# Second expert layer with the sub-tile outside and the chunks inside, and two steps of the pause moved

### What is the reference?

```python
h = h + attn(layernorm(h))                 # (128, 48, 256)
x = layernorm(h)
gate = x @ W_gate                          # 8 experts, the best 2 kept
mask = softmax(where(gate >= kth, gate, -inf))
hid = relu(x @ W1[e] + b1[e])              # 256 -> 1024
y = hid @ W2[e] + b2[e]                    # 1024 -> 256
h = h + (y * mask).mean over the 8 experts
```

### What does the change do?

The second layer of the loop over tiles goes through all chunks of the first sub-tile and then through all of the second; the last matmul of a pair of chunks in the second sub-tile signals that the pair was used. The parts of the second layer in the pause keep their order. In the pause GpSimd's split of expert 1's w2 stands ahead of the adds of the early rows, and VectorE makes the low part of the next x before the last pair of the early tile and not behind it.

```diff
--- before.py
+++ after.py
@@ -587,6 +587,7 @@
 
             meta_from_next(EARLY)
             meta_use(EARLY)
+            split_next(1, 1)
             pool.wait_ge(stored, 16 * GROUPS)
             pool.wait_ge(zero_out, 16)
             for t in range(EARLY - 1):
@@ -597,7 +598,6 @@
                     add_rows(y_early[t][:, s, :], ids_e[:, t, s:s + 1], s)
             meta_from_next(EARLY + 1)
             scatter_ids(EARLY)
-            split_next(1, 1)
 
             def expert(e, k, another, another_pair):
                 t0 = tile_of(pool, e)
@@ -1237,9 +1237,10 @@
             dve.wait_ge(stored, 16 * GROUPS)
             dve.wait_ge(x2_ready, STEPS)
             dve_split_w1(dve, 1, 1)
-            for q in range(HC // 2):
+            for q in range(HC // 2 - 1):
                 dve_pair(dve, 3, q, SUB)
             dve_low_x(dve, 5)
+            dve_pair(dve, 3, HC // 2 - 1, SUB)
             dve_y_early(dve, 2)
             dve.wait_ge(b2_in, 16)
 
@@ -1423,6 +1424,21 @@
                         last.then_inc(y_done, SUB // subs)
                 if c < HC - 1 and c % 2 == 1:
                     last.then_inc(pair_used, 1)
+
+        def pe_second_by_sub(pe, after, k, subs):
+
+            for s in range(subs):
+                for c in range(HC):
+                    if s == 0 and c % 2 == 0:
+                        pe.wait_ge(hl_ready, HC // 2 * after + c // 2 + 1)
+                    nc.tensor.matmul(bank_y[s][:], hh[:, c, P * s:P * s + P], w2hl[k][:, c, :],
+                                     start=(c == 0), stop=False)
+                    last = nc.tensor.matmul(bank_y[s][:, 0:D], hl[:, c, P * s:P * s + P], w2hl[k][:, c, 0:D],
+                                            start=False, stop=(c == HC - 1))
+                    if c == HC - 1:
+                        last.then_inc(y_done, SUB // subs)
+                    elif s == subs - 1 and c % 2 == 1:
+                        last.then_inc(pair_used, 1)
 
         def pe_y_free(pe, after, subs):
             for s in range(subs):
@@ -1580,7 +1596,7 @@
 
             def second(after, e, k, subs):
                 pe_y_free(pe, after, subs)
-                pe_second(pe, after, k, subs, range(HC))
+                pe_second_by_sub(pe, after, k, subs)
 
             each_expert(pe, first, second, lambda e, k: None)
 
```

### What does the profiler show before the change?

How to read it: one execution, slowest core, us unless ns; L and a number is a source line. 1 busy time by engine, 2 the same in 40 slices (tenths; PEclk the granted TensorE clock), 3 DMA queues, 4 the chain that set the end, 5 groups by cost and what they waited for, 6 DMA issues and landing times. The chain is left out here.

```text
span 846.3 us, 19353 instructions
## 1 busy us (share of the span) xinstructions
PE 818.7 (97%) x5484; PEld 738.1 (87%) x5485; DVE 560.9 (66%) x1338; ACT 381.9 (45%) x929; POOL 381.9 (45%) x455
## 2 busy tenths in 40 slices
PE   8999999999998899999999999999999999999994
PEld 6777788787898899998999999999999999999993
DVE  0777888898686577558755965485569558665553
ACT  0234767776545254434344533444353445334440
POOL 1232377777667245335333543364236335423333
PEclk9999999999999899999999999999999999999998
DMA  8606333344434533532362236323523631333322
GB/s 325 295 1 197 143 136 135 111 151 147 159 130 77 151 52 48 134 59 50 50 162 38 38 50 162 50 31 54 154 50 50 162 49 27 50 51 52 48 35 31
DMA packets 53579, 82.46 MB, mean 97 GB/s; under 512 B 5440, under 2 KB 44704, under 8 KB 53152
## 3 DMA queue, kind: packets, MB, share of 16 engines
q1 hardware_dynamic: 33584, 55.17, 19.5%
q0 software_dynamic: 19584, 26.67, 18.4%
q10 hardware_dynamic: 368, 0.10, 0.0%
HBM read 45.46 MB, written 36.47 MB: 97 GB/s over the span
## 5 line engine op out<-in xcount | busy, mean ns | idle before, releaser
L1418 PE MATMUL bank<-w2hl,hh 128*128 128x512 f32 x800 | 287.4, 401 | 3.5 <-DVE y L1017 3.4
L565 POOL DMA_INDIRECT out<-y,meta_i x98 | 158.9, 1621 | 246.4 <-DVE y L1024 225.3
L1403 PE MATMUL bank<-xh,w1h 128*128 128x256 f32 (+1 forms) x832 | 235.7, 283 | 5.5 <-issue 2.4
L1403 PE MATMUL bank<-xh,w1l 128*128 128x256 f32 (+1 forms) x832 | 234.8, 282 | 0.0
L1403 PE MATMUL bank<-xl,w1h 128*128 128x256 f32 (+1 forms) x832 | 234.8, 282 | 0.0
L712 ACT ACTIVATE hid<-bank,b_s 128x256 f32<-128x256 f32 (+1 forms) x416 | 170.8, 463 | 133.4 <-PE bank L1403 126.5
L1420 PE MATMUL bank<-w2hl,hl 128*128 128x256 f32 x800 | 225.2, 281 | 0.0
L1418 PEld LDWEIGHTS bank<-w2hl,hh 128*128 128x128 f32 x800 | 151.4, 189 | 36.8 <-DVE hl L1010 2.5
L1403 PEld LDWEIGHTS bank<-xh,w1h 128*128 128x128 f32 x832 | 159.4, 192 | 9.1 <-issue 6.1
L1403 PEld LDWEIGHTS bank<-xh,w1l 128*128 128x128 f32 x832 | 159.5, 192 | 0.0
L1403 PEld LDWEIGHTS bank<-xl,w1h 128*128 128x128 f32 x832 | 159.4, 192 | 0.0
(11 more groups left out here) (160 smaller groups left out, 1005.0 us busy)
## 6 DMA issues: line engine op xcount, KB each, us to landing
raw<-in_w SPq DMA_DIRECT2D x16, 1024.0 KB
xe<-expert_lists SPq DMA_DIRECT2D x53, 265.0 KB, 2.7
out<-h_all SPq DMA_DIRECT2D x12, 512.0 KB
h_all<-in_txt SPq DMA_DIRECT2D x2, 2048.0 KB, 16.0
px<-in_xp SPq DMA_DIRECT2D x5, 768.0 KB, 9.4
expert_lists<-pad SPq DMA_DIRECT2D x12, 265.0 KB, 3.1
out<-y,meta_i POOLq DMA_INDIRECT x98, 3.8
raw<-in_xp SPq DMA_DIRECT2D x2, 768.0 KB, 13.4
```

Source lines behind the costliest of these rows:

```text
L565: nc.gpsimd.indirect_dma_start(out=out, out_offset=bass.IndirectOffsetOnAxis(ap=ids, axis=0), in_=source, in_offset=None, bounds_check=TOK ...
L1403: last = nc.tensor.matmul(bank[:, TILE * (c % 2):TILE * (c % 2) + n], w[:, d, P * c:P * c + P], x[:, d, 0:n], start=(d == 0 and i == 0), s ...
L1418: nc.tensor.matmul(bank_y[s][:], hh[:, c, P * s:P * s + P], w2hl[k][:, c, :], start=(c == 0), stop=False)
```

### How fast was the old version?

| | |
|---|---|
| median of 3 runs | 849.18 us |
| the profiled execution | 849.74 us, span 846.3 us |
| TensorE busy | 818.7 us (97%) |
| VectorE busy | 560.9 us (66%) |
| ScalarE, GpSimd busy | 381.9 us (45%), 381.9 us (45%) |
| L1418, second layer, hh (512 columns) | 800 matmuls, 401 ns mean; idle before 3.5 us, of it 3.4 for the drain L1017 |
| L1420, second layer, hl (256 columns) | 800 matmuls, 281 ns mean |
| L1008, L1010, VectorE's hh and hl of a pair | medians near 0.43 and 0.69 us; the longest L1010 5.139 us |
| L1017, L1024, drain and bias, one sub-tile | 476 and 477 ns |
| waits of TensorE from 300 us on | 3.4 us for the drain, 2.4 us issue |

### What was predicted before the run?

The prediction took the tile loop to be bound by TensorE, busy 97% of the span. With +8 us from drain waits in the loop and net -2 us in the pause, it forecast 855.0 us, range 845.0 to 862.0.

### Faster or slower?

Run time went up by 0.89%.

The kernel after takes 858.56 us (median of 4 runs, 856.02 to 860.09) against 849.78 us for the kernel before in the same session; the ratio is 1.0089, with a 95% interval of 1.0045 to 1.0132. It is slower by about 8.8 us. The profiled execution took 856.02 us, span 854.2 us, 7.9 us longer than the span of before (846.3 us).

What follows compares the result with a forecast made beforehand.

Steps and rivals of the forecast that it cites:

- the matmuls cost the same: Loop's second layer: the change leaves every matmul in place, so the steady part can hardly gain; no separate size.
- an ordinary tile hides the late release: Loop, ordinary tile: the drain ends about 4.1 us after the layer, hidden by 6.2 us of next first layer and transposes.
- The wait per expert: Loop, at GpSimd's w2 split: one to two more pairs behind the hold, some 1.9 us of drain wait, six times.
- the 3.4 us taken off for waits already paid: Loop: bank-drain waits the kernel before already had, subtracted from the six new waits to give +8 us.
- The last tile: Hinted at only as where the old drain chain already waited: the time for a full chain grows there; no size.
- The pause: Before the loop: gains up to -8 us, but the split from 260.8 holds VectorE till about 265.7; net -2 us.
- The clock term: Pause: the earlier split sends the next weights about 10 us sooner, so a granted clock of 0.75 over 10 us could go.
- A clock drop behind that gap: Pause: low_x put to 268.6, 2.7 us later than before, with a clock drop likely there; no separate size.

### Why was the prediction right?

The forecast was 855.0 us (845 to 862), slower with a chance of 0.7; the kernel took 858.56 us against 849.78 us.

**The main cause** is that the new order gives VectorE its buffers back late, in the last 3/8 of the second layer, once per expert in the same few microseconds in which GpSimd's split of w2 holds VectorE. Each half alone costs nothing that the times show: with the new order but no split in the loop the kernel took 846.14 us, with the split but the old order 848.86 us in the same session, and with neither 847.67 us against 847.76 us in another. Together they cost about 8 us and more: the new order alone, without the two moves in the pause, took 856.68 us against 848.86 us, and the old order of matmuls with only the signals given late took 859.54 us. The trace of the kernel after shows it as six waits of about 1.46 us (8.76 us in all, against 0.85 us of before) for the drain of the banks.

**That the matmuls cost the same** in either order was right: 399 and 401 ns for the 512-column one, and 0.35 us from the start of one such pair of matmuls (512 and 256 columns) to the next in both.

**That an ordinary tile hides the late release** was right. In the tile behind the wait at 488.05 us the drain ended at 497.06 us and TensorE needed the banks at 499.81 us, 2.75 us later. With the new order but no split in the loop there is no such wait in any tile but the last. One size in this step does not add up: four pairs of 1.15 us and 0.87 us of drain, less the 2.06 us of the layer that are left when the first pair comes free, put the drain's end 3.4 us behind the layer and not 4.1. Measured are 3.48 us from the start of the layer's last matmul. The slack was larger than forecast, and no term of the sum was built on it.

**The wait per expert** was forecast as 1.9 us and was 1.44 us. The step said that fewer pairs would be finished when the hold begins, with the hold at its old place. It moved too: the drain of the tile before it came later, hence GpSimd's two adds to the output and the split behind them (478.84 to 480.71 us). In both orders, around 480 us, it is the third pair's hl that is held, and one pair stands behind it; what slides is the whole chain, by 1.44 us against the end of the layer. Six times that, less the 0.85 us paid before at those places, is 7.9 us against the 8 us that was forecast. That agreement is luck, for two errors in the terms all but cancelled: the wait per expert was put too long, and the 3.4 us taken off for waits already paid included 2.50 us of the last tile, which stayed and grew to 3.43 us.

**The last tile** was hinted at, as a place where the old order already waited, but it got no size in the sum. It costs 0.93 us more of wait, and behind it 1.28 us more: after 3.43 us of idleness the granted clock was 0.66 from 838 to 843 us, where after 2.50 us it had stayed at 1.00 in 831 to 836 us. The 512-column and the 256-column matmul together then took 0.64 us instead of 0.35, and from its first matmul's start to its last one's the layer took 6.84 us instead of 5.49, which accounts for the tail's 1.28 us. That part varies with the execution: in a kernel with the old order and only the two moves in the pause the clock fell to 0.66 there behind a wait of only 2.33 us, and in two other kernels with the old order it stayed at 1.00 behind the same 2.33 us. The last tile's 2.2 us and the pause's 2 us, which did not come, are about what the forecast of 855.0 us is short of the measured 858.56.

**The pause** was forecast at -2 us. No gain was measured: 850.54 us with the two moves alone against 848.86 us, an interval of -2.1 to +3.3 us. The places were right and the lengths near: the split could start only at 260.60, it held VectorE's copy for 4.79 us, xl was ready at 268.04 (forecast 268.6), and TensorE waited 4.56 us once in place of 2.13 and 2.57. The clock term was mis-sized. The gains that were named add up to 7.2 us (2.1, 2.57 and 2.5 for a clock of 0.75 over 10 us), not to 8; the gap that stays, 2.1 and 2.7 us, leaves 2.4 of them. A clock drop behind that gap was forecast as likely, but the sum of -2 holds next to nothing for it. In the kernel with the moves alone the clock averaged 0.90 and 0.76 in the 20 us from 260 us on, a shortfall of 1.0 + 2.4 = 3.4 us, which is what the kernel before had at 280 to 300 us (0.75 and 0.91, also 3.4 us). In both, about 0.5 us of it falls into the gap itself, so the matmuls lost about 2.9 us. The profiled execution of the kernel after shows a shortfall of only 1.7 us (0.90 and 0.93); it was the shortest of its four, and how long the clock stays low differs from execution to execution. With VectorE doing the split itself behind its drain nothing was held, and the kernel took 843.15 us against 847.76 us. That is the gain that the prediction bounded at 8 us and then took away again for the held VectorE; 4.6 us of it came.

The Trainium skill, SBUF — State Buffer, "Who interferes with whom", says that GpSimd and VectorE share one pair of ports as an exclusive lock. By it a VectorE copy or cast can contend with GpSimd, where it runs in a mode that takes both of VectorE's port pairs, and so does an operation with two SBUF inputs against a GpSimd instruction that reads SBUF. An operation with at most one SBUF input outside those modes does not. The traces agree: the held ones are the cast L1008 (4.79 us, else 0.43) and L1010 with two SBUF inputs (5.00 us, else 0.69), while the subtraction L996, which reads PSUM and SBUF, took its usual 0.69 us at 273.78 us in the kernel before, inside GpSimd's split of 271.19 to 276.35 us. That the drain L1017, which also reads PSUM, would go through was not tried: it always stood behind a held one.

**The drain waits are the whole price of the order in the loop.** At first sight 2 us are missing: the new order alone cost 10.5 us more than the same order without the split, and its six waits add up to 8.8 us. The rest belongs to the split and not to the order. From the start of one second layer to the next an ordinary full tile takes 11.75 us in every kernel. The six tiles with the split took together 2.57 us more than six such tiles in the kernel before and 10.43 us more with the new order alone. Without the split it was 0.16 us in the old order and 0.12 us in the new. So the order costs 7.9 us with the split and nothing without it. With the 0.93 us of the last tile that is 8.8 us, and by 8.8 us the loop was longer in the trace of the new order alone than in that of before (536.31 us against 527.51, between the same marks). The split itself costs 2.4 us even in the old order, of which the trace names only 0.85 us as waits; 0.25 us of each wait stand under the modelled end of the transposes ahead of it. These 2.4 us do not show in the time of whole executions (847.67 us without the split, 847.76 us with it, an interval of about 2.3 us either way).

### What carries over to other kernels?

When a loop order changes, list for each buffer the moment at which it is given back and not only the work done; a release that slides from the first quarter to 5/8 of a stage moves the whole chain behind it, and the slack must be read in the tile with the rarest and longest disturbance, not in the ordinary one. Here GpSimd's split, which reads two operands from SBUF, stopped VectorE's casts and two-input operations for up to 5.1 us, while the subtraction that takes one of its inputs from PSUM ran on. So such a step is best placed where VectorE is idle or works from PSUM, or given to VectorE itself: in the pause that took 2.28 us in place of a hold of 4.8 us. And when a step is moved to start earlier, ask what it will meet there: the moved split reached its goal and cost the same at another place.

### What did the runs show of the hardware?

- In the six cases of the kernel after and in its pause the held VectorE instruction ended shortly behind GpSimd's split: 0.28 us behind it for the cast, which takes 0.43 us when nothing holds it, and 0.54 to 0.55 us for the two-input operation, which takes 0.69. A second one was never held by the same split, since everything behind it ran at its usual length (0.41, 0.69, 0.87 us).
- After a gap of 2.13 us the granted clock stayed at 1.00 in the profiled execution of before (windows 260 to 280 us), but was 0.96 and 0.87 in those windows with the sub-tile order alone, whose pause is the same. Near the end, after a gap of 2.33 us, it was 0.66 in the kernel with the pause's moves alone and 1.00 in two others. After the gap of 2.57 us in the kernel before it was 0.75 over 10 us. So behind a gap of 2.1 to 2.3 us it varies between executions. After the gaps of 3.3 us and more it was below 1.00 in each window looked at, and the first matmuls then ran at half their rate (0.64 us for 768 columns, near 1.2 GHz, against 0.35).
- A low clock in one place can hide part of a wait in another. In that same trace of the order alone TensorE waited only 0.19 us for xe instead of 2.57. It took 1.50 us longer from the gap to the wait, and the transfer of xe, issued at the same distance behind the gap, was there 0.87 us sooner after its issue (7.44 us against 8.31).
